# Wider GpSimd adds and a quarter of one more chunk in an attention kernel's softmax sums

## What was changed

GpSimd adds two heads in one instruction, so that the five chunks take 10 adds of 128x1024 in place of 20 of 128x512. An eleventh add puts the first 128 of the 512 queries of the seventh chunk (`prob[6]`), all four heads, into the accumulator. The sums' matmuls of that chunk leave those 128 queries out. ScalarE waits for the eleventh add before it overwrites `prob[6]`.

```diff
         ADDED = 6
-        A = HG * (ADDED - 1)
+        WIDE = 2
+        STEPS = HG // WIDE
+        PARTLY = BLK // 4
+        A = STEPS * (ADDED - 1) + 1
...
                 for k, part in enumerate(parts):
+                    at = PARTLY if k == 1 else 0
                     for h in range(HG):
-                        last = nc.tensor.matmul(bank[h * DH:(h + 1) * DH, :], ones_block[:], part[:, h, :],
+                        last = nc.tensor.matmul(bank[h * DH:(h + 1) * DH, at:BLK], ones_block[:], part[:, h, at:BLK],
                                                 start=k == 0, stop=k == len(parts) - 1, tile_position=(0, h * DH))
...
                 for kc in range(1, ADDED):
-                    for h in range(HG):
-                        pool.wait_ge(read_out, place(n, kc * HG + h) + 1)
+                    for step in range(STEPS):
+                        heads = slice(step * WIDE, (step + 1) * WIDE)
+                        pool.wait_ge(read_out, place(n, kc * HG + heads.stop - 1) + 1)
                         if kc > 1:
-                            pool.wait_ge(pool_added, n * A + (HG * (kc - 2) + h + 1))
-                        nc.gpsimd.tensor_tensor(total[:, h, :], prob[0][:, h, :] if kc == 1 else total[:, h, :],
-                                                prob[kc][:, h, :], ALU.add).then_inc(pool_added, 1)
+                            pool.wait_ge(pool_added, n * A + (STEPS * (kc - 2) + step + 1))
+                        nc.gpsimd.tensor_tensor(total[:, heads, :], prob[0][:, heads, :] if kc == 1 else total[:, heads, :],
+                                                prob[kc][:, heads, :], ALU.add).then_inc(pool_added, 1)
+                pool.wait_ge(read_out, place(n, ADDED * HG + HG - 1) + 1)
+                pool.wait_ge(pool_added, n * A + A - 1)
+                nc.gpsimd.tensor_tensor(total[:, :, 0:PARTLY], total[:, :, 0:PARTLY], prob[ADDED][:, :, 0:PARTLY], ALU.add
+                                        ).then_inc(pool_added, 1)
...
                         if kc < ADDED:
-                            act.wait_ge(pool_added, (n - 1) * A + HG * max(kc, 1))
+                            act.wait_ge(pool_added, (n - 1) * A + STEPS * max(kc, 1))
+                        elif kc == ADDED:
+                            act.wait_ge(pool_added, (n - 1) * A + A)
```

## The computation

```python
q = split_heads(layernorm(x) @ Wq.T)          # 8 x 16 x 1024 x 32
k = split_heads(ctx @ Wk.T)
v = split_heads(ctx @ Wv.T)
scores = einsum('bhqd,bhkd->bhqk', q, k) / sqrt(32)
attn = softmax(where(mask, scores, -inf))     # the sums of exp over keys are what the change touches
x = x + merge_heads(einsum('bhqk,bhkd->bhqd', attn, v)) @ Wo.T
xn = layernorm(x)
xr, xk = mu_r * xn + (1 - mu_r) * shift(xn), mu_k * xn + (1 - mu_k) * shift(xn)
out = x + sigmoid(xr @ W_r) * (square(relu(xk @ W_k)) @ W_v)
```

## Baseline

| | |
|---|---|
| time, median of 3 runs | 3143.72 us (3142.24 to 3146.02) |
| the profiled execution's own time, and its span | 3143.51 us, 3141.7 us |
| busy over the span: TensorE, VectorE, ScalarE, GpSimd | 97%, 69%, 49%, 56% |
| mean granted clock of TensorE | 0.982 |
| of 262 us in the attention stage (1000 to 1262): TensorE, VectorE, ScalarE, GpSimd busy | 262.00, 201.57, 172.06, 249.97 us |

### Profiler output for the unedited kernel

The page is one execution under the profiler, slowest core; times in us unless marked ns, Lnnn a source line. Parts: engine busy times, 40 slices in busy tenths (PEclk is TensorE's granted clock), DMA queues, the critical chain, the costliest instruction groups (busy, mean ns, idle before and its releaser), DMA issues. The chain is left out here.

```text
span 3141.7 us, 46798 instructions
## 1 busy us (share of the span) xinstructions
PE 3039.7 (97%) x16048; PEld 2007.1 (64%) x16048; DVE 2167.1 (69%) x3801; ACT 1553.1 (49%) x2894; POOL 1772.7 (56%) x1353
## 2 busy tenths in 40 slices
PE   8999999789999999999999999999986999999998
PEld 6888888545555555555555555555535888888887
DVE  5444455277777777777777777777726777777875
ACT  3222222136666666666666666666653433433442
POOL 0000000049999999999999999999971222222120
PEclk9999999879999999999999999999987999999999
DMA  6655555443232323232323232323203233233221
GB/s 216 214 192 209 190 207 177 153 118 96 69 96 69 96 69 96 69 96 69 96 69 96 69 96 70 96 70 96 59 25 108 67 107 107 64 96 107 91 69 54
DMA packets 209970, 331.20 MB, mean 105 GB/s; under 512 B 40064, under 2 KB 74952, under 8 KB 209800
## 3 DMA queue, kind: packets, MB, share of 16 engines
q1 hardware_dynamic: 209800, 329.06, 34.6%
HBM read 209.20 MB, written 118.10 MB: 104 GB/s over the span
## 5 line engine op out<-in xcount | busy, mean ns | idle before, releaser
L686 DVE TENSOR_REDUCE b_part_max<-b_m 128x1 f32<-128x512 f32 x2048 | 1259.4, 678 | 408.6 <-PE b_m L601 408.6
L643 POOL TENSOR_TENSOR b_acc<-b_acc,b_prob 128x512 f32<-128x512 f32 x1024 | 1276.3, 1301 | 0.0
L672 ACT ACTIVATE b_prob<-b_score 128x512 f32<-128x512 f32 x2048 | 1039.0, 623 | 301.7 <-PE b_score L562 191.3
L562 PE MATMUL b_score<-b_q_stack,b_k_stack 99*128 99x512 f32 x2048 | 843.7, 417 | 14.5 <-DMA b_q_stack<-b_max_half 13.4
L601 PE MATMUL b_m<-b_k_stack,b_q_stack 97*128 97x512 f32 x2048 | 817.0, 408 | 23.5 <-DMA b_k_stack<-mask_rows 23.2
L562 PEld LDWEIGHTS b_score<-b_q_stack,b_k_stack 99*128 99x128 f32 x2048 | 385.9, 189 | 370.4 <-issue 211.2
L574 PE MATMUL b_out<-b_prob,b_v_in 128*32 128x512 f32 x4096 | 494.9, 601 | 1.0 <-ACT b_prob L672 1.0
L601 PEld LDWEIGHTS b_m<-b_k_stack,b_q_stack 97*128 97x128 f32 x2048 | 393.4, 192 | 114.8 <-DVE b_part_max L686 44.4
L643 POOL TENSOR_TENSOR b_acc<-b_prob 128x512 f32<-128x512 f32 x256 | 320.6, 1288 | 133.2 <-ACT b_prob L672 133.2
L252 POOL TENSOR_TENSOR a_rstd<-a_variance,a_power 128x4 f32<-128x4 f32 x16 | 16.2, 1012 | 527.6 <-DVE a_variance L312 527.6
L574 PEld LDWEIGHTS b_out<-b_prob,b_v_in 128*32 128x32 f32 x4096 | 107.1, 109 | 238.8 <-issue 176.5
(11 more groups left out here) (92 smaller groups left out, 2805.2 us busy)
## 6 DMA issues: line engine op xcount, KB each, us to landing
b_q_stack<-q_half SPq DMA_DIRECT2D x192, 256.0 KB, 4.5
b_k_stack<-k_half SPq DMA_DIRECT2D x384, 128.0 KB
q_half<-a_q_out SPq DMA_DIRECT2D x32, 1024.0 KB, 5.4
k_half<-a_k_out SPq DMA_DIRECT2D x32, 1024.0 KB, 5.8
a_x_in<-in_x_dram SPq DMA_DIRECT2D x16, 1024.0 KB, 7.7
a_c_in<-in_ctx_dram SPq DMA_DIRECT2D x16, 1024.0 KB, 5.5
v_rows<-a_v_out SPq DMA_DIRECT2D x64, 256.0 KB, 3.0
b_v_in<-v_rows SPq DMA_DIRECT2D x32, 512.0 KB, 6.8
```

The source lines that it names most:

```text
L562: nc.tensor.matmul(score[place(n, u) % RING][:], k_stack[p][:, h, kc * P:(kc + 1) * P], q_stack[p][:, n % 2, h, :], start=True, stop=True) ...
L643: nc.gpsimd.tensor_tensor(total[:, h, :], prob[0][:, h, :] if kc == 1 else total[:, h, :], prob[kc][:, h, :], ALU.add).then_inc(pool_added, 1)
L672: nc.scalar.activation(prob[kc][:, h, :], score[place(n, u) % RING][:], ACT.Exp).then_inc(read_out, 1)
L686: nc.vector.tensor_reduce(part_max[t % 2][:, col, j:j + 1], bank[:], mybir.AxisListType.X, ALU.max).then_inc(m_free, 1)
```

## Timing with the edit

Run time stayed within half a per cent, down by 0.41%.

| | before | after |
|---|---|---|
| median, 6 runs each | 3143.82 us (3142.21 to 3146.02) | 3130.33 us (3129.78 to 3133.54) |
| ratio after to before, 95% interval | | 0.9959, 0.9947 to 0.9972 |
| the profiled execution, its span | 3143.51 us, 3141.7 us | 3130.54 us, 3128.7 us |

The kernel became 13.5 us faster by the medians, 0.43%; the ratio in the table puts it at 0.41%, and its interval lies clear of 1. TensorE's timeline after the change shows the sums of one half: the accumulator, then the chunks with the shorter matmuls (the row carries the shape of the first of its sixteen), then the next score.

What follows compares the result with a forecast made beforehand. The prediction took TensorE to bound the attention stage: 3143.7 us, less 13.3 for columns leaving its queue, plus 1.3 given back in the last half, gave about 3131.7 us, with a range of 3127.5 to 3145.

Steps and rivals of the forecast that it cites:

- TensorE bounds the stage, and the quarter of a chunk is worth 0.21 us a half, 13 us in all: Attention stage: TensorE is always busy and in order, so fewer sums columns save about 0.21 us in some 62 halves.
- GpSimd still fits under the new half: Attention stage: ten wide adds 24.4 us, quarter chunk 1.25, wait perhaps 0.1; about 25.75 us inside a half of 25.89.
- The mis-sized term: GpSimd's wide adds in attention: priced at 2.33 ns a column and 0.11 us fixed, ten taking 24.4 us.
- The last half gives back 1.3 us: End of attention: GpSimd's end lies on the path, starts one unit later and works 0.8 us longer; costs about 1.3 us.
- The part for GpSimd's longer work: Last attention half: GpSimd works 0.8 us longer, part of the about 1.3 us given back.
- The later start: Last attention half: GpSimd starts one unit later, part of the about 1.3 us given back.
- The way to the other side: Attention stage: wide add costs two narrow ones, GpSimd needs about 26.3 us a half, about 3153 us; chance of slower 0.14.
- both misjudged terms: GpSimd in attention: ten wide adds at 24.4 us, and about 1.3 us given back in the last half.

## Afterwards

### Why the prediction was right

The main cause of the gain is TensorE's shorter queue. A quarter of the columns of one chunk's sums is 0.22 us of every half (1.83 us for two chunks before, 1.61 after), and TensorE, busy through the whole stage, passes it straight on: 26.11 us a half before, 25.89 after, 13.0 us in 60 halves. With those columns left out and nothing else changed (the sums then lack a part), the kernel took 3129.15 us; with twice as many left out, 3116.47, and the half was 25.69 us. With GpSimd's adds widened and the columns kept it took 3139.24 in one set and 3145.24 in the next, on another chip, where the kernel before had 3143.69 and 3145.14; the half stayed at 26.13 and 26.12 us.

Point by point:

- **TensorE bounds the stage, and the quarter of a chunk is worth 0.21 us a half, 13 us in all: right.** It measured 0.217 us a half between the traces before and after. That TensorE is busy in every microsecond, the reason given, does not suffice alone: in a run that GpSimd held back, it still read 497 of 500 us. The runs that left out columns alone bear the step out.
- **GpSimd still fits under the new half: right, for a larger margin than forecast.** The forecast gave its adds 25.75 us, just inside 25.89. They took 24.93 us, as long as before the change (24.91), and left 0.96 us idle. The mis-sized term is the wide add: 2.44 us forecast, 2.35 measured, ten times a half. It was read off a line through the narrow add (1.30 us) and the mean of a longer operation of 2048 columns (4.89 us) in the feed-forward stage. That mean is not of the same line. The operation's fastest instance takes 4567 ns, and the line through the narrow and wide adds of the attention stage (1.301 and 2.388 us, so 1.087 for 512 columns) gives 2.388 + 2 x 1.087 = 4.56 us. The mean therefore holds some 0.3 us of something else, which made the slope too steep and the fixed part too small: 0.11 us in place of 1.301 - 1.087 = 0.21. The source view of that operation before the change (ns: least, median, most):

```profile
L871 POOL TENSOR_TENSOR c_a_half<-c_a_in,c_a_half x15: 4567/4879/4947, 2416.0 to 3059.8; 128x2048 fp32r<-128x2048 f32 x15
```

  The Trainium skill (SBUF — State Buffer, section Who interferes with whom) says that a VectorE instruction with two inputs in SBUF contends with a GpSimd instruction that reads SBUF. The trace before the change agrees. All 14 slow instances (4.87 to 4.95 us) begin 0.20 to 0.27 us behind the start of a VectorE add of two tiles in SBUF that takes 0.68 us, so with 0.4 to 0.5 us of it to go; the one fast instance (4.57 us) begins 0.44 us ahead of such a VectorE instruction, which then takes 4.68 us itself. VectorE's adds and one slow instance beside them, out of the timeline:

```profile
2462.95 5.70 DVE L1139 TENSOR_TENSOR o_nat<-o_nat,c_x 128x512 f32<-128x512 f32 x2
...
2463.22 4.88 POOL L871 TENSOR_TENSOR c_a_half<-c_a_in,c_a_half 128x2048 fp32r<-128x2048 f32 x1 [16.49 <-ACT c_a_half L962]
```

  No run here took VectorE's instructions away, so this cause of the 0.3 us is read from the trace and not shown by an experiment.
- **The last half gives back 1.3 us: right in sign between the two traces, too large, and its size is not firm.** TensorE's wait for the last add grew from 0.68 to 1.42 us, 0.74 us. The part for GpSimd's longer work (0.8 us) was the same error of the wide add: its adds of the last half took 24.73 us before and 24.71 after. The later start came: GpSimd's first add followed ScalarE's first exponential of that half by 0.73 us before and 1.22 after, 0.49 us later. But with the wide adds alone the wait was 1.49 us in one execution and absent in another, so one pair of executions does not settle what is given back.
- **The way to the other side, GpSimd as the bound if a wide add saves nothing: a real mechanism, that did not happen.** With the quarter on GpSimd and the adds kept narrow, the kernel took 3150.49 us and the half 26.26, and GpSimd had no idle time between its runs of adds. The forecast for that case was 3153. So the widening is what makes the quarter affordable, though it shortens nothing by itself: ten wide adds save 1.4 us of GpSimd a half, and the quarter's add needs 1.4.

The forecast of 3131.7 us came within 1.4 us of the measured 3130.33, helped by the fact that both misjudged terms belong to an engine with time to spare, save for half a microsecond at the end. A miss this small is also luck: the six executions before the change spread over 3.8 us, and so do the six after it.

### What to carry to other kernels

When one engine is busy through a stage, price a change by what leaves that engine's queue there, and treat the other engine's added work as a yes-or-no question: does it still fit in the shortened period? Answer that from operations of the same stage, by the distance between starts; an operation from another stage can be slower for reasons of its own, which its least and median duration give away. That an engine reads full does not yet make it the bound: where GpSimd set the pace, TensorE still read over 99% busy, and taking work off each engine alone told the two apart. And a wait that the profile puts down to one of several semaphores may not be that engine's: if its total moves to another name when the engine gets faster, and the period stays, it cost nothing.

### What the runs showed of the hardware

- GpSimd's add of two float32 tiles has a fixed part worth removing: 20 adds of 128x512 took 24.91 us, 10 adds of 128x1024 took 23.47 to 23.50. Ten instructions fewer saved 1.4 us, 0.14 us each.
- An add on GpSimd that waits for the add just ahead of it starts 0.14 us after that one's end (1547.33 against 1528.39 + 18.80 = 1547.19). Adds that wait for one two or four places back overlap with their predecessor.
- GpSimd and VectorE slowed each other where both worked on two tiles in SBUF: two VectorE adds of 128x512, of which one takes 0.68 us, took 5.70 us together beside a GpSimd instruction of 4.88 us; the same GpSimd instruction took 4.57 us when it began ahead of VectorE's.
- A program whose median moved by 0.14% in one set (3139.24 against 3143.69 us, interval 0.9979 to 0.9997) did not move in the next, on another chip (3145.24 against 3145.14), with the same kernel. A difference of that size is to be repeated before it is explained.
